# Last attention layer: row maxima of every block from the high parts, four heads at once in row tiles, with scores and maxima in one rotation of six PSUM banks

## The chip, the cores and the metric

The kernel runs on the 8 NeuronCores of one Trainium2 chip. Each core computes one image of the batch and none waits for another. A core has five engines that work side by side, each through its own queue in order: PE (TensorE, matmul; its weight loads are listed as PEld), DVE (VectorE), ACT (ScalarE), POOL (GpSimd) and SP (which here only issues DMAs). They meet through semaphores. PE writes to PSUM alone, which has 8 banks of 128 partitions x 512 floats.

The metric is the device time of the slowest core in microseconds (us), the median of several runs; less is better.

## The reference, cut to what matters

Four attention layers follow one another on `x` of 256 channels x 32 x 32 pixels per image (N = 1024 tokens). The first three are single-head layers and are not touched. The last is:

```python
qkv = (tokens @ w_proj + b_proj).reshape(B, N, NUM_HEADS, 3 * HEAD_DIM)   # 8 heads of 32
q, k, v = jnp.split(qkv, 3, axis=-1)
attn = jnp.einsum('bihd,bjhd->bijh', q, k) * SCALE                        # 32 ** -0.5
attn = jax.nn.softmax(attn, axis=2)                                       # over the keys j
res = jnp.einsum('bijh,bjhd->bihd', attn, v).reshape(B, N, NUM_HEADS * HEAD_DIM)
out = res @ w_out + b_out + tokens
```

The softmax subtracts from each score of a query a value near the largest score of that query. The same value is subtracted for all keys, so it cancels in the quotient: it must keep the exponentials in range and need not be exact.

## The kernel before

The last layer splits q and k (after the projection) into a high part, a matmul type of shortened mantissa, and the low rest. For each head, three pieces of 32 rows (high, low, high against high, high, low) are stacked by DMA to 96 rows, so that one matmul with a contraction over 96 rows gives the full product. A 97th row holds ones on the side of k and the negated maximum of each query on the side of q.

The work is cut into BLK = 4 blocks: 2 groups of 4 heads, each with 2 chunks of 512 queries. A block has 8 steps, one for each tile of 128 keys, so there are 32 steps. In a step PE computes the scores of 4 heads, keys x 512 queries, one PSUM bank each (`score3`, L659), ACT takes their exponentials (L898) into `probs3`, PE weighs the values with those of the step before (`weigh3`, L670, four heads side by side in the columns of the array, all into bank 3), and at every second step from step 4 on it adds the denominators, a pair of steps summed first by POOL (`denominators`, L677, bank 4).

The maxima of a block must be known before its scores. Those of block 0 come from the high parts alone (`first_maxima`, L611): four matmuls with a contraction over 32 rows, each in its own quarter of the array's rows. Those of blocks 1 to 3 come from the stacks: 96 single matmuls of 96 rows (`row_max3`, L631), each followed by a reduction on DVE (L1198) that takes a bank of 512 keys to one column. They run four steps ahead: 4 before step 0, 6 in each of the first six steps, then 4 in each, the last in step 19. When all 32 of a block are reduced, DVE joins the halves (L1204), PE turns the result (`turn_max3`, L638, at the step with `jt == 4`), ACT copies it (L883) and SP places it as the 97th row (L342).

The banks: scores use 0, 1, 2 in turn, maxima 5, 6, 7 in turn; from step 21 on, without maxima, scores have four banks. Bank 3 and bank 4 are for values and denominators. Each engine's order is written out by hand as loops over the steps; there is no scheduler. On PE a step is

```python
                for hd in range(HG):
                    score3(s, hd)
                    for c in maxima[hd:hd + 1]:
                        row_max3(c)
```

then the further maxima, `weigh3(s - 1)`, the denominators, and the turn. On DVE a step is the step's reductions, with one part of the division of the block before (`invert_denominators`, L1222 to L1228) in the steps 3 to 5 of blocks 1 to 3. A score of the next step can start once ACT has read the bank it is given (`ring3_free`), a maximum once DVE has (`max3_done`).

## Time and profile before

| | |
|---|---|
| three runs | 369.81, 369.87, 367.29 us; median 369.81 |
| the profiled execution | 369.2 us; span of its slowest core (core 0) 367.4 us |
| spans of the cores | 363.7 to 367.4 us |
| granted TensorE clock, mean of each core | 0.975 (core 0) to 0.998 |
| PE busy in the span of core 0 | 335.1 us, 91% |
| DVE, ACT, POOL busy | 219.7, 168.3, 156.1 us |
| last layer's steps | from 241.5 us (first maximum of block 1) to 359 us |

The profiled execution is that of the slowest core; the 1.8 us between its span and its time lie around the span. A busy share of the whole span says little of the last layer, which is read from its own stretches: how far apart the matmuls of one line start, and what ended a wait.

### The profile page before, as it was taken

The page shows a single profiled execution, that of the slowest core. Times are in us where ns is not written, and L with a number is a line of the kernel's source. Part 1 is how long each engine was busy: PE and PEld are TensorE (multiplying, and loading weights), DVE is VectorE, ACT ScalarE, POOL GpSimd, SP SyncE. Part 2 cuts the span into 40 slices and gives each one's busy share as a digit, 9 for nine tenths or more (in the row PEclk, how much of TensorE's full clock was granted, in tenths as well). Part 3 has the DMA queues.
Part 4 walks back from the last instruction along what each step waited for, and adds up shares of the span by engine and source line. Part 5 has one row for each costly group of instructions (what it writes and reads, how often), then busy time and mean ns, then how long its engine had stood idle before and what let it go on. Part 6 is the DMA issues. An engine that isn't in the chain of part 4 may idle for free.

```text
span 367.4 us, 4606 instructions; the slowest of 8 cores (363.7 to 367.4 us)
## 1 busy us (share of the span) xinstructions
PE 335.1 (91%) x1776; PEld 231.1 (63%) x1776; DVE 219.7 (60%) x361; ACT 168.3 (46%) x301; POOL 156.1 (42%) x92
## 2 busy tenths in 40 slices
PE   0599999999999999999789988789999999999993
PEld 0478887887888878888468756555454454433331
DVE  0375769743856795546974286759877867701014
ACT  1043365420524652424972315344456657678720
POOL 0110555500005564000991613564555775799920
PEclk9969999999899999999999999979999999999999
DMA  6930000000000000000000043568000000000011
GB/s 105 293 125 2 1 0 2 1 2 0 0 2 0 0 3 1 2 0 0 2 0 2 0 101 92 142 140 201 17 1 2 0 1 2 0 3 1 2 57 57
DMA packets 6438, 12.48 MB, mean 34 GB/s; under 512 B 1584, under 2 KB 1776, under 8 KB 6416
## 3 DMA queue, kind: packets, MB, share of 16 engines
q1 hardware_dynamic: 5792, 11.11, 11.5%
q10 hardware_dynamic: 432, 0.67, 1.1%
q0 software_dynamic: 192, 0.39, 0.5%
q8 instruction: 14, 0.23, 0.3%
q14 instruction: 8, 0.07, 0.1%
HBM read 4.80 MB, written 1.05 MB: 16 GB/s over the span
## 4 chain that ended last, share of the span: by engine, by line
PE 74%; DVE 18%; DMA 4%; ACT 2%; issue 1%; ACTq 0%; POOL 0%
PE banks L366 31%; PE banks L659 9%; PE banks L670 8%; PE banks L631 6%; PE banks L499 4%; PE banks L677 4%; DVE row_max L1100 4%; DVE half_max L1210 4%; DMA small<-in_small 4%; PE banks L446 3%; DVE full_max L1103 2%; DVE half_max L1198 2%; PE banks L697 2%; DVE turned L1111 2%; PE banks L449 1%; PE banks L611 1%
## 5 line engine op out<-in xcount | busy, mean ns | idle before, releaser
L1198 DVE TENSOR_REDUCE half_max<-banks 128x1 f32<-128x512 f32 x96 | 59.8, 681 | 20.3 <-PE banks L631 20.2
L366 PE MATMUL banks<-turned,v_hi 128*128 128x512 f32 x192 | 60.4, 396 | 0.0
L940 POOL TENSOR_TENSOR rden<-den,neg_one 128x1 f32<-128x1 f32 x24 | 13.0, 541 | 91.1 <-ACT probs L797 91.1
L659 PE MATMUL banks<-turned 97*128 97x512 f32 x128 | 49.9, 434 | 0.3 <-ACT h L898 0.3
L942 POOL TENSOR_TENSOR probs<-probs,rden 128x1024 f32<-128x1024 f32 x24 | 45.5, 1895 | 1.9
L631 PE MATMUL banks<-turned 96*128 96x512 f32 x96 | 40.2, 428 | 2.3 <-ACT probs3b L877 1.4
L659 PEld LDWEIGHTS banks<-turned 97*128 97x128 f32 x128 | 24.2, 196 | 28.4 <-issue 11.7
L797 ACT ACTIVATE probs<-banks,bias 128x1024 f32<-128x1024 f32 x24 | 26.8, 1117 | 28.7 <-DVE bias L1104 25.1
L366 PEld LDWEIGHTS banks<-turned,v_hi 128*128 128x128 f32 x192 | 35.1, 188 | 7.4 <-issue 0.7
L1111 DVE TENSOR_TENSOR turned<-banks,turned 128x512 fp32r<-128x512 f32 x48 | 30.8, 683 | 13.4 <-ACT turned L803 13.4
L803 ACT ACTIVATE turned<-banks 128x512 fp32r<-128x512 f32 x48 | 26.4, 596 | 24.3 <-PE banks L499 24.3
L366 PE MATMUL banks<-turned,v_lo 128*128 128x512 f32 x96 | 37.5, 391 | 0.0
L1100 DVE TENSOR_REDUCE row_max<-banks 128x1 f32<-128x1024 f32 x24 | 29.3, 1219 | 7.7 <-PE banks L366 7.0
L499 PE MATMUL banks<-ident_mean,probs 128*128 128x128 f32 x192 | 25.9, 276 | 3.9 <-DVE turned L1111 3.0
L499 PEld LDWEIGHTS banks<-ident_mean,probs 128*128 128x128 f32 x192 | 21.6, 141 | 9.7 <-POOL probs L942 5.6
L1210 DVE TENSOR_REDUCE half_max<-banks 128x2 f32<-128x1024 f32 x16 | 18.8, 1220 | 11.9 <-PE banks L611 11.8
L366 PE MATMUL banks<-h_hi,u_hi 128*128 128x512 f32 x64 | 25.8, 404 | 0.0
L631 PEld LDWEIGHTS banks<-turned 96*128 96x128 f32 x96 | 19.2, 201 | 10.2 <-DVE half_max L1198 4.6
L366 PE MATMUL banks<-h_hi,u_lo 128*128 128x512 f32 x64 | 25.0, 391 | 0.0
L366 PE MATMUL banks<-h_lo,u_hi 128*128 128x512 f32 x64 | 24.9, 389 | 0.0
L1116 DVE SCALAR_TENSOR_TENSOR xa<-banks,o_b,xa 128x512 f32<-128x512 f32 x12 | 9.0, 748 | 21.6 <-PE banks L366 21.6
L366 PEld LDWEIGHTS banks<-turned,v_lo 128*128 128x128 f32 x96 | 18.0, 188 | 3.9
(164 smaller groups left out, 624.0 us busy)
## 6 DMA issues: line engine op xcount, KB each, us to landing
raw<-in_w SPq DMA_DIRECT2D x4, 512.0 KB, 14.4
turned<-u_lo SPq DMA_DIRECT2D x24, 64.0 KB, 2.0
turned<-v_lo SPq DMA_DIRECT2D x12, 128.0 KB, 2.3
turned<-v_hi SPq DMA_DIRECT2D x12, 128.0 KB, 2.3
turned<-u_hi SPq DMA_DIRECT2D x18, 64.0 KB, 2.0
out<-xa SPq DMA_DIRECT2D x4, 256.0 KB, 2.5
raw<-in_w SPq DMA_DIRECT2D x1, 768.0 KB, 15.1
xa<-in_x ACTq DMA_DIRECT2D x1, 512.0 KB, 10.0
```

What stands on the lines that cost most here:

```text
L366: ins = mm(dst, lhs[i], rhs[j], start=first and n == 0, stop=last and n == 2)
L499: ins = nc.tensor.transpose(turn_bank(half)[:, j, :], probs[:, it % PB, tile(half * TCH + j)], ident)
L631: mm(max_bank(c), stacks[g][0][0:ST, ch, hd, tile(t)], stacks[g][1][0:ST, half, hd, :], start=True, stop=True).then_inc(max3_made, 1)
L659: mm(dst, stacks[g][1][0:ST + 1, jt // TCH, hd, tile(jt % TCH)], stacks[g][0][0:ST + 1, ch, hd, :], start=True, stop=True).then_inc(ring3_ ...
L670: ins = mm(banks[D * hd:D * (hd + 1), PV_BANK, :], v3[:, jt, (n // NCH * HG + hd) * D:(n // NCH * HG + hd + 1) * D], probs3[s % PB3][:, hd ...
L797: run(probs[:, it % PB, :], pair(2 * (it % 2)), ACT.Exp, bias=bias[:, it:it + 1], scale=SCALE_C if l < 2 else 1.0, accum_out=den[:, it:it ...
L803: run(turned_half(0, it, half), turn_bank(half), ACT.Copy).then_inc(turned_hi[l], 1)
L942: tt(probs[:, it % PB, :], probs[:, it % PB, :], rden[:, it:it + 1].to_broadcast([P, N]), ALU.mult).then_inc(p_done[l], 1)
L1100: link(nc.vector.tensor_reduce(row_max[:, at], pair(2 * (it % 2)), AX_X, ALU.max))
L1111: tt(turned_half(1, it, half), turn_bank(half), turned_half(0, it, half).bitcast(F32), ALU.subtract).then_inc(turned_lo[l], 1)
L1198: nc.vector.tensor_reduce(half_max[:, n % 2, m // NCH, m % NCH:m % NCH + 1], max_bank(c), AX_X, ALU.max).then_inc(max3_done, 1)
L1210: nc.vector.tensor_reduce(of_heads[:, at:at + 2, t], banks[:, FIRST_BANK + at:FIRST_BANK + at + 2, :], AX_X, ALU.max).then_inc(first_done, 1)
```

## The change

Three things change together.

1. The maxima of blocks 1 to 3 are computed as those of block 0 were: from the high parts, one group of four heads at once in row tiles of 32 rows. 96 single matmuls become 24 groups of four. The 96 reductions on DVE stay, one for each bank.
2. Scores and maxima share the banks 0, 1, 2, 5, 6, 7 as three pairs that rotate by one pair a step. A step's scores take two pairs, its group of maxima the third and the first again. A matmul waits for whoever last used its bank, ACT or DVE (`await_bank`). A group waits for all its four banks before its first matmul.
3. The order: a step's group comes after the scores, the weighing and the denominators, just ahead of the next step's scores. One group is ahead of step 0; steps 1, 3 and 5 have two groups, the other steps up to 19 have one. On DVE a part of the division now stands between the second and the third reduction of a group.

```diff
+        def maxima_before(s):
+            return min((3 * s + 2) // 2, s + LEAD, (BLK - 1) * GROUPS3)
...
+        USES, _pairs = [], PAIRS3          # PAIRS3 = ((0, 1), (2, 5), (6, 7)), LATE3 = (0, 1, 2, 5)
+        for _s in range(-1, STEPS3):
+            _groups = maxima_by(_s) if _s >= 0 else range(maxima_before(0))
+            if _s % NT == ROWS_AT + 1 and 0 < _s // NT + 1 < BLK:
+                USES.append((("rows", _s // NT + 1, 0), _pairs[0][1] if _groups else LATE3[-1]))
+            if _s >= 0:
+                USES += [(("score", _s, hd), (_pairs[0] + _pairs[1])[hd] if _groups else LATE3[hd]) for hd in range(HG)]
+            for _k, _c in enumerate(_groups):
+                USES += [(("max", _c, hd), (_pairs[2] + _pairs[0], _pairs[1] + _pairs[2])[_k][hd]) for hd in range(HG)]
+            if len(_groups) == 1:
+                _pairs = _pairs[1:] + _pairs[:1]
...
+            def await_bank(*use):
+                if TAKEN_FROM[use]:
+                    pe.wait_ge(*use_done(TAKEN_FROM[use]))
+
+            def group_maxima(c):
+                n, t, half = group_of(c)
                 g, ch = n // NCH, n % NCH
...
+                for hd in range(HG):
+                    await_bank("max", c, hd)
+                for hd in range(HG):
+                    rows = slice(D * hd, D * (hd + 1))
+                    mm(max_bank(c, hd), qk3[g][0][0][rows, tile(ch * TCH + t)], qk3[g][1][0][rows, chunk(half)], start=True, stop=True).then_inc(max3_made, 1)
...
             for s in range(STEPS3):
                 n, jt = s // NT, s % NT
-                maxima = list(maxima_by(s))
                 for hd in range(HG):
                     score3(s, hd)
-                    for c in maxima[hd:hd + 1]:
-                        row_max3(c)
-                for c in maxima[HG:]:
-                    row_max3(c)
                 if s:
                     weigh3(s - 1)
                 for k in sum_pairs(s):
                     denominators(k)
+                for c in maxima_by(s):
+                    group_maxima(c)
                 if jt == ROWS_AT and n + 1 < BLK:
                     turn_max3(n + 1)
...
+            def group_maxima(c, of_group):
+                n, t, half = group_of(c)
+                for hd in of_group:
+                    at = hd * TCH + t
+                    dve.wait_ge(max3_made, HG * c + hd + 1)
+                    nc.vector.tensor_reduce(half_max[:, n % 2, at, half:half + 1], max_bank(c, hd), AX_X, ALU.max).then_inc(max3_done, 1)
+                if (c + 1) % GROUPS3 == 0 and hd == HG - 1:
+                    dve.wait_ge(max3_done, HG * (c + 1))
+                    join_halves(n)
```

PE's queue at an ordinary step, steps 8 and 9. L659 is `score3` and L631 `row_max3` before; in the changed file L669 is `score3`, L644 `group_maxima`, L670/L680 `weigh3`, L677/L687 `denominators`. Before:

```order
L659 MATMUL banks<-turned 128x512 [waits ring3_free]
L631 MATMUL banks<-turned 128x512 [waits max3_done]
L659 MATMUL banks<-turned 128x512 [waits ring3_free]
L631 MATMUL banks<-turned 128x512 [waits max3_done]
L659 MATMUL banks<-turned 128x512 [waits ring3_free]
L631 MATMUL banks<-turned 128x512 [waits max3_done]
L659 MATMUL banks<-turned 128x512 [waits ring3_free]
L631 MATMUL banks<-turned 128x512 [waits max3_done]
L670 MATMUL banks<-probs3a,raw 32x512 [waits pv3_copied,ring3_free]
L670 MATMUL banks<-probs3a,raw 32x512 x3
```

and now:

```order
L687 MATMUL banks<-probs3b,ones 32x512 [waits sum3_done]
L687 MATMUL banks<-probs3b,ones 32x512 x3
L644 MATMUL banks<-v_lo,v_hi 128x512 [waits ring3_free,max3_done]
L644 MATMUL banks<-v_lo,v_hi 128x512 x3
L669 MATMUL banks<-turned 128x512 [waits ring3_free] x2
L669 MATMUL banks<-turned 128x512 [waits max3_done] x2
L680 MATMUL banks<-probs3a,raw 32x512 [waits pv3_copied,ring3_free]
L680 MATMUL banks<-probs3a,raw 32x512 x3
```

A score waited only for ACT; now the third and fourth score of a step wait for DVE, for the first two reductions of the group that stands directly ahead of them, and the weighing stands behind those two scores.

PE's queue at the end of step 4, where the maxima of block 1 are turned (L638 before, L651 now). Before:

```order
L670 MATMUL banks<-probs3a,raw 32x512 [waits ring3_free]
L670 MATMUL banks<-probs3a,raw 32x512 x3
L677 MATMUL banks<-h,ones 32x512 [waits sum3_done]
L677 MATMUL banks<-h,ones 32x512 x3
L638 MATMUL banks<-ident_mean,head_max 16x128 [waits ring3_free,head_max_made]
L659 MATMUL banks<-turned 128x512 [waits ring3_free]
```

and now:

```order
L687 MATMUL banks<-h,ones 32x512 [waits sum3_done]
L687 MATMUL banks<-h,ones 32x512 x3
L644 MATMUL banks<-u_lo,u_hi 128x512 [waits ring3_free,max3_done]
L644 MATMUL banks<-u_lo,u_hi 128x512 x3
L651 MATMUL banks<-ident_mean,head_max 16x128 [waits ring3_free,head_max_made]
L669 MATMUL banks<-turned 128x512 [waits ring3_free] x2
L669 MATMUL banks<-turned 128x512 [waits max3_done] x2
```

The turn had the weighing and the denominators between it and the last maximum of its block; now it follows directly on the last group of its block, and the next scores stand behind it. In blocks 2 and 3 the last group of the block comes a step earlier than the turn.

## Rows read from the trace of the kernel before

**Rows 1.** The page's part 1: engine, busy us (share of span), instructions.
```profile
PE 335.1 (91%) x1776; PEld 231.1 (63%) x1776; DVE 219.7 (60%) x361; ACT 168.3 (46%) x301; POOL 156.1 (42%) x92
```

**Rows 2.** Instructions in time, steps 8 to 10: start, duration, engine, line, count [idle before].
```profile
279.02 1.07 PE L670 MATMUL banks<-raw 128*32 128x512 f32 x8
...
280.88 0.50 PE L659 MATMUL banks<-turned 97*128 97x512 f32 x1
...
281.22 0.39 PE L631 MATMUL banks<-turned 96*128 96x512 f32 x1
...
281.65 2.48 DVE L1198 TENSOR_REDUCE half_max<-banks 128x1 f32<-128x512 f32 x4 [1.45 <-PE banks L631]
...
282.62 0.39 PE L631 MATMUL banks<-turned 96*128 96x512 f32 x1
...
282.94 1.07 PE L670 MATMUL banks<-probs3a,raw 128*32 128x512 f32 x8
...
283.94 0.50 PE L659 MATMUL banks<-turned 97*128 97x512 f32 x1
...
286.02 1.07 PE L670 MATMUL banks<-probs3b,raw 128*32 128x512 f32 x8
```

**Rows 3.** Instructions by line, 200 to 370 us: busy, mean ns, idle before.
```profile
L1198 DVE TENSOR_REDUCE half_max<-banks 128x1 f32<-128x512 f32 x96 | 59.8, 681 | 20.3 <-PE banks L631 20.2
L631 PE MATMUL banks<-turned 96*128 96x512 f32 x96 | 40.2, 428 | 2.3 <-ACT probs3b L877 1.4 <-DVE half_max L1198 0.3
```

**Rows 4.** Instructions in time around a group of row tiles in block 0.
```profile
225.28 0.40 PE L366 MATMUL banks<-h_hi,w_qkv_lo 128*128 128x512 f32 x1
...
225.60 0.51 PE L611 MATMUL banks<-u_lo,u_hi 32*128 32x512 f32 x4
...
226.04 0.50 PE L366 MATMUL banks<-h_hi,w_qkv_hi 128*128 128x512 f32 x1
226.14 2.36 DVE L1210 TENSOR_REDUCE half_max<-banks 128x2 f32<-128x1024 f32 x2 [2.57 <-PE banks L611]
```

**Rows 5.** Instructions in time in step 3, where maxima wait for DVE.
```profile
257.27 3.68 DVE L1198 TENSOR_REDUCE half_max<-banks 128x1 f32<-128x512 f32 x6 [0.46 <-PE banks L631]
...
259.21 0.19 PEld L631 LDWEIGHTS banks<-turned 96*128 96x128 f32 x1 [0.41 <-DVE half_max L1198]
259.63 0.16 PEld L670 LDWEIGHTS banks<-raw 128*32 128x32 f32 x8 [0.24 <-issue]
```

**Rows 6.** DVE in time: the join of the halves of block 1.
```profile
263.92 0.19 DVE L1204 TENSOR_REDUCE head_max<-half_max 128x16 f32<-128x32 f32 x1
```

**Rows 7.** Instructions in time, PE and ACT: the turn of block 2.
```profile
294.78 0.38 PE L638 MATMUL banks<-ident_mean,head_max 128*16 128x128 f32 x2
295.09 0.50 PE L659 MATMUL banks<-turned 97*128 97x512 f32 x1
```

**Rows 8.** ACT in time: the copy of block 2's turned maxima.
```profile
295.20 0.27 ACT L883 ACTIVATE u_w_hi<-banks 16x128 fp32r<-16x128 f32 x1 [1.57 <-PE banks L638]
```

**Rows 9.** PE in time, core 0: first maximum, and the weighing in step 1.
```profile
241.54 0.93 PE L631 MATMUL banks<-turned 96*128 96x512 f32 x3 [1.45 <-ACT probs3b L877]
...
251.37 1.07 PE L670 MATMUL banks<-h,raw 128*32 128x512 f32 x8
```

**Rows 10.** Stretches of core 0: busy (x) PE, PEld, DVE, ACT, POOL; PE clock, DMA.
```profile
246.00:248.00 2.00, 2.00 (x6) 1.45 (x5) 1.69 (x3) 0.91 (x2) 0.32 (x1) 0.50 0.88 201
250.00:252.00 2.00, 1.92 (x13) 0.72 (x11) 2.00 (x4) 1.05 (x2) 0.00 (x0) 1.00 0.90 206
```

**Rows 11.** PE in time, core 1: the same two places.
```profile
240.15 0.94 PE L631 MATMUL banks<-turned 96*128 96x512 f32 x3 [1.45 <-ACT probs3b L877]
...
249.00 1.06 PE L670 MATMUL banks<-h,raw 128*32 128x512 f32 x8
```

**Rows 12.** PE in time, core 0: the weighing in steps 7 and 20.
```profile
275.94 1.07 PE L670 MATMUL banks<-probs,raw 128*32 128x512 f32 x8
...
320.83 1.06 PE L670 MATMUL banks<-probs3b,raw 128*32 128x512 f32 x8
```

More of the change, by code:

```diff
@@ L259, in unit_index @@
             return UNITS.index((kind, g, ch))
-        RING = []
-        for _s in range(STEPS3):
-            if _s % NT == ROWS_AT + 1 and _s // NT + 1 < BLK:
-                RING.append(("rows", _s // NT + 1, 0))
-            RING += [("score", _s, hd) for hd in range(HG)]
-        def ring(*use):
-            n = RING.index(use)
-            return n, banks[:, RING_BANK[n], :]
-        def ring_before(use):
-            return max((n + 1 for n in range(use) if RING_BANK[n] == RING_BANK[use]), default=0)
@@ new lines, in build, with ring, use_done @@
+        BANK_OF, TAKEN_FROM, _last = dict(USES), {}, {}
+        for _use, _bank in USES:
+            TAKEN_FROM[_use] = _last.get(_bank)
+            _last[_bank] = _use
+        LAST_ON = {b: _last[b] for b in PROJ_BANKS}
+        RING = [use for use, _ in USES if use[0] != "max"]
+        def ring(*use):
+            return RING.index(use), banks[:, BANK_OF[use], :]
+        def use_done(use):
+            if use[0] == "max":
+                return max3_done, HG * use[1] + use[2] + 1
+            return ring3_free, RING.index(use) + 1
@@ L1253, in _ @@
             for c in range(maxima_before(0)):
-                row_max3(c)
+                group_maxima(c, range(HG))
             for s in range(STEPS3):
                 n, jt = s // NT, s % NT
-                maxima = list(maxima_by(s))
-                for c in maxima[0:2]:
-                    row_max3(c)
-                if n and 0 <= jt - DIVIDE_AT < DIVIDE_PARTS - 1:
+                dividing = n and 0 <= jt - DIVIDE_AT < DIVIDE_PARTS - 1
+                for c in maxima_by(s):
+                    group_maxima(c, range(HG // 2))
+                    if dividing and c == maxima_before(s):
+                        invert_denominators(n - 1, jt - DIVIDE_AT)
+                    group_maxima(c, range(HG // 2, HG))
+                if dividing and not maxima_by(s):
                     invert_denominators(n - 1, jt - DIVIDE_AT)
-                for c in maxima[2:]:
-                    row_max3(c)
             for t in range(CT):
```

62 lines of the change are left out of this document (19 added, 43 removed).

## The prediction

> **What bounds the kernel now.** The page's engine totals come first: PE is busy 91% of the span [rows 1]. That is an average, so I went to the instructions in time inside the last layer [rows 2]. A step with denominators takes 282.94 - 279.02 = 3.92 us from weighing to weighing, one without takes 286.02 - 282.94 = 3.08, a pair 7.00. Inside, PE never stops: the matmuls from 281.22 to 282.62 start 1.40/6 = 0.233 us apart, a weighing holds PE for 1.00 until the next score starts, the first score after it holds it for 0.34, the last matmul before a weighing for 0.32. The denominators add 3.92 - 3.08 = 0.84, say 0.85. DVE's four reductions take 2.48 us and then DVE waits 1.45 for PE. So the ordinary step is bound by PE.
>
> Not all steps are. The steps 0 to 5 carry six maxima each, there DVE sets the pace: six reductions in 3.68 us, 0.60 apart, the last one ending 0.68 after its start. A maximum waits for a bank, its weights start at 259.21, which is 0.06 after the third reduction ended (257.27 + 1.20 + 0.68 = 259.15), and the weighing follows 0.42 later, not 0.32, because the matmul ahead of it came alone [rows 5].
>
> **What is removed and added on PE.** 96 matmuls [rows 3] at 0.233 go, 22.4 us. 24 groups come. What a group costs is seen in block 0, where the same form runs [rows 4]: it starts 0.32 after the matmul ahead (0.09 more than usual) and the next ordinary matmul starts 0.44 after it. Four separate ones would take 0.93. If PE stayed the bound, 24 x 0.49 = 11.8 us would be saved. The Trainium skill ("TensorE: Matmul & The Clock Gate", section "Measured speedup vs the span model") measured 3.07x for four row tiles of 32 rows. By that rule a group would hold PE for 0.93/3.07 = 0.30, an estimate from that page, and the saving would be 15.1 us; the row's 0.44 stays in the sum.
>
> The 96 reductions on DVE stay: nothing is saved there.
>
> **The new wait.** The order of the changed kernel shows the third and fourth score of a step waiting for DVE's reductions of the group directly ahead of them, and the weighing behind these scores. I count from the start of a group:
> - DVE starts at 0.54 (226.14 - 225.60) [rows 4];
> - its second reduction ends 0.60 + 0.68 later, at 1.82;
> - the fourth score starts 0.06 later [rows 5], at 1.88 (ready by PE alone: 0.44 + 0.34 + 2 x 0.233 = 1.25);
> - it came alone, so the weighing starts 0.42 later [rows 5], at 2.30;
> - the next group starts 1.00 later [rows 2], at 3.30, or with denominators at 4.15.
>
> The DVE loop itself (0.54 + 2.48 + 0.06 = 3.08) is ready before that. So a pair takes 7.45 where it took 7.00, although PE's own work in a pair fell to 2.57 + 3.42 = 5.99. ACT is no bound: a score's bank is read long before its next use, and four exponentials fit in any step. The division parts on DVE (at most 0.7) stand behind the second reduction, in steps followed by slack, and cost nothing.
>
> Switching PE from the column tiles of the weighing straight to row tiles is in no row of before. I take it as the switch from column tiles to the full array, 0.15 (the 1.00 less the weighing's own 0.85). The ends are 0 and twice that; it occurs 19 times, so -2.9 to +2.8 us.
>
> **Steps 7 to 20.** From the weighing in step 7 to that in step 20 there are 13 steps, 6 with denominators: 7 x 3.30 + 6 x 4.15 = 48.0 us. Before: 320.83 - 275.94 = 44.9 [rows 12]. **+3.1.**
>
> **Steps 1 to 7.** In steps 1, 3 and 5 two groups follow each other. The second waits for the first's second reduction (1.88); the next step's four scores wait for reductions three to six, the sixth ending at 0.54 + 5 x 0.60 + 0.68 = 4.22; the weighing comes at 4.22 + 0.06 + 0.42 = 4.70, so weighing to weighing takes 5.70. Step 4 has a stall of its own: the turn now stands directly behind the last group of block 1, so it waits for all four reductions (3.02), for the join (0.04 later, 0.19 long [rows 6]) and 0.06: it starts 3.31 after the group. In the old order the weighing, the denominators and two further reductions' time lay between, and it did not wait. The first score follows at 3.62 (0.31 later [rows 7]); the second's bank also holds the turned rows, which ACT copies 0.42 after the turn's start in 0.27 [rows 8], so it starts at 4.06, the fourth at 4.53, the weighing at 4.85. With 1.85 ahead of the group: 6.70 from step 4's weighing to step 5's, where an ordinary step takes 4.15. In blocks 2 and 3 the block's last group comes a step earlier and the turn waits for nothing. Sum: 5.70 + 3.30 + 5.70 + 6.70 + 5.70 + 4.15 = 31.2 us. Before: 275.94 - 251.37 = 24.6 [rows 9, 12]. **+6.7.**
>
> **The start.** Before, 16 maxima had to pass through DVE by the weighing in step 1: 249.00 - 240.15 = 8.85 us after the first maximum on core 1 [rows 11]. Now two groups stand ahead of it: 3.08 from the first to the second, 2.30 from that to the weighing, 5.4 in all. **-3.5.** The groups need no stacks. The first scores do, but the old kernel's first maxima needed stacks too at 241.54 and waited last for ACT. Core 0 took 9.83 there [rows 9], 1.0 more than core 1, with its clock granted at 0.50 (1.2 GHz) [rows 10]; core 1's mean clock over its whole span was 0.998. Since my base is core 0's time, I let the changed kernel pay this 1.0 too.
>
> **From step 20 on** nothing changes in order or banks; the stretch moves as a whole.
>
> **Sum:** -3.5 + 6.7 + 3.1 = +6.3 us on the profiled execution's 369.2 gives **375.5 us**. That execution is 0.6 below the median of the three runs, 369.81; against the median it is 1.5% slower.
>
> **Rivals.**
>
> A. *PE stays the bound* (8%). For it: PE is busy 91%, 11.8 us of its work go, and before the step waited for DVE nowhere after step 7. It needs the third and fourth score to find their banks read, that is DVE 0.6 us earlier than the rows say. The time would be 369.2 - 11.8 = 357.4. By the skill's 3.07x it would be 354.1.
>
> B. *Smaller waits, within 1%* (20%). The Trainium skill ("TensorEngine Tiling (Array Packing)", section "PSUM Bottleneck") holds that after a fourfold speedup the copy out of PSUM may be the bound. As a mechanism here: only the loop of group, four reductions and next group sets the pace, and the scores' waits do not reach the weighing. Worked out from rows: 3.08 without and 3.42 with denominators, so 42.1 us in steps 7 to 20 (-2.8); 5.48 for a double step, 29.6 us in steps 1 to 7 (+5.1); start 4.65 (-4.2); together -1.9, 367.3 us. Against it: the scores stand ahead of the weighing in PE's queue, and each must wait. The other way into this band is my own mechanism with its smallest constants: DVE starting 0.43 after the group, as after an ordinary matmul (281.65 - 281.22) [rows 2], some 22 times (-2.4), and a free switch (-2.9): 370.2 us.
>
> C. *More time at 1.2 GHz* (12%). Core 0's clock fell after PE had waited 1.45 us at 241.54 [rows 9, 10], and one spell cost 1.0. The stall in step 4 is nearly 2.9 us, and at the start PE now does less per us. One or two spells more on the slowest core: 377 to 379.
>
> That the four matmuls do not run side by side is hardly possible after [rows 4], and would change little: a group of 0.93 would still end before the third score's bank is free.
>
> **How the numbers follow.** My forecast's case has 60%, 373.5 to 378. A measurement of this kernel tells about 1% from no change, here 3.7 us: over 373.5 is slower, under 366.1 faster. Case C adds its 12% to slower (72%), B is the 20% within 1%, A the 8% faster. The range runs from the small constants (370.5) to the large switch or two clock spells (379); outside it are A, part of B and a little above, about 2 in 10.
>
> **What would show it.** In the changed profile: the 24 groups start some 0.02 apart inside and DVE starts 0.54 later; the waits list shows scores waiting for the reductions of maxima, about 0.6 us a step; weighings in steps 7 to 20 lie 3.3 and 4.15 apart by turns; one PE gap of nearly 3 us ahead of the first turn inside the steps; the weighing of step 1 comes about 3.5 us earlier than before relative to the first maximum; PE shows idle time in every step up to 19. The forecast falls if pairs take 7.0 or less, which would mean that a reduction frees its bank or a group its result earlier than the rows say, or that the weighing no longer stands behind the last score; and it is too low if the groups follow the weighing by much more than 1.00.

## The result, and the profile after

| | before | after |
|---|---|---|
| runs measured together | 368.55 us median (367.23 to 369.87) | 384.58 us median (383.17 to 387.46) |
| ratio | | 1.043, 95% interval 1.039 to 1.047: slower |
| the profiled execution | 369.2 us, span 367.4 | 385.34 us, span 383.5 (core 6) |
| spans of the cores | 363.7 to 367.4 | 377.2 to 383.5 |
| mean granted clock, by core | 0.975 to 0.998 | 0.942 to 0.964 |

Executions in which some cores, a die or a pair, showed a lower granted clock than the rest are left out of all times and ratios in this document, which leaves none for one kernel further down (e8); single cores outside the slower ones are still read.

The forecast was 375.5 us with a range of 370.5 to 379.0. The sign was right, the size was not: the profiled execution lies 9.8 us above the forecast.

The page of the changed kernel, its totals and the two lines by slices that matter:

```profile
PE 342.3 (89%) x1776; PEld 220.0 (57%) x1776; DVE 219.5 (57%) x361; ACT 168.6 (44%) x301; POOL 155.8 (41%) x92
...
PE   0699999999999999997799898788789999999994
...
PEclk9999999999899999999999999665769999999999
```

PE's busy time *rose*, from 335.1 [rows 1] to 342.3 us, although a group holds PE for half of what four single matmuls did. Work does not grow by being removed; each matmul must have become longer. The third line says where: from the 26th to the 30th slice (240 to 288 us) the granted clock is 5 to 7 tenths.

Now the ordinary step, where the forecast's main term was. Core 6, steps 18 and 19 (start, duration, engine, line, operation [idle before <- releaser]); it is the counterpart of [rows 2]:

```profile
318.80 1.06 PE L680 MATMUL banks<-probs3b,raw 128*32 128x512 f32 x8
...
319.80 0.51 PE L644 MATMUL banks<-v_lo,v_hi 32*128 32x512 f32 x4
...
320.24 1.94 PE L669 MATMUL banks<-turned 97*128 97x512 f32 x4
320.33 2.48 DVE L1208 TENSOR_REDUCE half_max<-banks 128x1 f32<-128x512 f32 x4 [0.82 <-PE banks L644]
...
322.10 1.07 PE L680 MATMUL banks<-h,raw 128*32 128x512 f32 x8
...
322.99 1.04 PE L687 MATMUL banks<-raw,ones 128*32 128x512 f32 x8
...
323.96 0.51 PE L644 MATMUL banks<-v_lo,v_hi 32*128 32x512 f32 x4
```

Group to weighing 322.10 - 319.80 = 2.30, weighing to group 1.00 without denominators and 1.86 with them, weighing to weighing 3.30. DVE starts 0.53 after the group. Those are the forecast's numbers to 0.01. The four scores hold PE for 1.13 us when they wait for nothing (0.34 + 2 x 0.233 + 0.32, from [rows 2]); here the weighing follows 1.86 after the first of them (322.10 - 320.24), because the third and the fourth wait for DVE: 0.73 us of waits in a step. The group holds PE for 0.44 as in [rows 4], and its switch out of the column tiles costs the 0.15 that was assumed.

The same core in step 4, where block 1's maxima are turned:

```profile
266.84 1.94 PE L680 MATMUL banks<-probs3a,raw 128*32 128x512 f32 x8
...
268.55 1.93 PE L687 MATMUL banks<-h,ones 128*32 128x512 f32 x8
...
270.42 0.61 PE L644 MATMUL banks<-u_lo,u_hi 32*128 32x512 f32 x4
...
271.06 2.48 DVE L1208 TENSOR_REDUCE half_max<-banks 128x1 f32<-128x512 f32 x4 [3.79 <-PE banks L644]
273.57 0.19 DVE L1214 TENSOR_REDUCE head_max<-half_max 128x16 f32<-128x32 f32 x1
273.81 0.39 PE L651 MATMUL banks<-ident_mean,head_max 128*16 128x128 f32 x2 [2.79 <-DVE head_max L1214]
```

The stall ahead of the turn is there, 2.79 us, with the turn 3.39 after the group (forecast 3.31). But the weighing's eight matmuls take 1.94 and not 1.06: PE runs at 1.2 GHz (granted clock 0.50). The stretches of core 6 (width; busy us of PE, PEld, DVE, ACT, POOL with counts; granted clock; DMA share; GB/s):

```profile
240.00:252.00 12.00, 8.55 (x34) 3.04 (x33) 6.51 (x11) 5.50 (x10) 8.00 (x4) 0.72 0.71 162
252.00:264.00 12.00, 10.34 (x40) 3.31 (x40) 7.44 (x13) 4.45 (x8) 4.72 (x2) 0.57 0.44 103
264.00:276.00 12.00, 9.21 (x34) 3.38 (x34) 5.93 (x11) 3.32 (x7) 2.33 (x1) 0.64 0.01 2
276.00:288.00 12.00, 10.44 (x44) 3.10 (x43) 5.70 (x10) 3.52 (x8) 4.52 (x1) 0.65 0.00 0
288.00:300.00 12.00, 11.27 (x63) 3.77 (x66) 8.69 (x15) 8.33 (x17) 6.93 (x2) 1.00 0.00 1
```

The clock has two levels here, 0.50 and 1.00 (1.2 and 2.4 GHz). A mean of 0.72 over 12 us is then 12 x 0.28/0.5 = 6.7 us at the low one; the four stretches make 6.7 + 10.3 + 8.6 + 8.4 = 34 us. The same sum for core 0 of the kernel before, with the clock of 0.72 in its first such stretch and 1.00 in the three after, gives 6.7. From 288 us on the changed kernel is at full clock.

The ledger, with "weighing s" for the start of the values' matmuls in step s:

| stretch | before, core 0 | forecast | after, core 6 |
|---|---|---|---|
| weighing 1, us into the span | 251.37 | 247.9 | 247.86 |
| weighing 1 to 7 | 24.6 | 31.2 | 41.09 |
| weighing 7 to 20 | 44.9 | 48.0 | 48.1 |
| weighing 20 to the end | 46.6 | unchanged | 46.5 |

The whole miss is in one line, and it is 9.9 us. Step by step on core 6, from weighing 1 on: 7.06, 4.77, 7.15, 9.30, 6.63 and 6.18 us, where the forecast had 5.70, 3.30, 5.70, 6.70, 5.70 and 4.15: between 0.9 and 2.6 more in every one. Other cores took 39.0 to 41.3 for these six steps and 48.1 for the thirteen after.

### The profile page after: what moved, and what is told of

Same layout as the page of the kernel before. It is cut to its first block, busy times and chain, and to the rows that moved or that the text cites. A ratio compares the mean times of both kernels' runs of the same rounds, so it can differ in the third digit from the quotient of the medians.

```text
span 383.5 us, 4652 instructions; the slowest of 8 cores (377.2 to 383.5 us)
## 1 busy us (share of the span) xinstructions
PE 342.3 (89%) x1776; PEld 220.0 (57%) x1776; DVE 219.5 (57%) x361; ACT 168.6 (44%) x301; POOL 155.8 (41%) x92
## 4 chain that ended last, share of the span: by engine, by line
PE 69%; DVE 23%; DMA 4%; ACT 2%; issue 1%; ACTq 0%; POOL 0%
PE banks L378 30%; PE banks L680 9%; PE banks L669 8%; DVE half_max L1208 7%; PE banks L687 4%; PE banks L511 4%; DVE row_max L1108 4%; DVE half_max L1220 4%; DMA small<-in_small 4%; PE banks L644 3%; PE banks L458 3%; DVE full_max L1111 2%; PE banks L708 2%; DVE turned L1119 2%; PE banks L461 1%
## 5 line engine op out<-in xcount | busy, mean ns | idle before, releaser
L1208 DVE TENSOR_REDUCE half_max<-banks 128x1 f32<-128x512 f32 x96 | 59.5, 682 | 38.5 <-PE banks L644 38.5
L669 PE MATMUL banks<-turned 97*128 97x512 f32 x128 | 53.3, 503 | 3.0
L669 PEld LDWEIGHTS banks<-turned 97*128 97x128 f32 x128 | 24.1, 207 | 34.0 <-DVE half_max L1208 18.7
L805 ACT ACTIVATE probs<-banks,bias 128x1024 f32<-128x1024 f32 x24 | 26.8, 1117 | 28.7 <-DVE bias L1112 25.1
L906 ACT ACTIVATE probs<-banks 128x512 f32<-128x512 f32 x28 | 14.8, 602 | 9.9 <-PE banks L669 9.8
L992 POOL TENSOR_TENSOR probs3b<-probs3b,h 128x2048 f32<-128x2048 f32 x3 | 13.7, 4557 | 12.3 <-PE banks L680 11.7
```

Source lines behind the costliest of these rows:

```text
L669: mm(ring("score", s, hd)[1], stacks[g][1][0:ST + 1, jt // TCH, hd, tile(jt % TCH)], stacks[g][0][0:ST + 1, ch, hd, :], start=True, stop=T ...
L805: run(probs[:, it % PB, :], pair(2 * (it % 2)), ACT.Exp, bias=bias[:, it:it + 1], scale=SCALE_C if l < 2 else 1.0, accum_out=den[:, it:it ...
L1208: nc.vector.tensor_reduce(half_max[:, n % 2, at, half:half + 1], max_bank(c, hd), AX_X, ALU.max).then_inc(max3_done, 1)
```

## The experiments

**Theory.** The chain of waits is as forecast; the missing 9.9 us is the low clock, and the clock is low because PE has too little to do between the waits of steps 0 to 6 (pairs of groups, the turn, the start). **Rivals.** The waits themselves are longer than forecast in these steps (another bank, DMA traffic of the stacks, which takes a share of 0.71 and 0.44 in the first two stretches above); or the row tiles as such bring the clock down; or the whole loss is the new order's waits, and the clock only colours them.

All results first. Each ratio is to the kernel before on the same chip. The stretches are of the profiled execution; two figures are the ends over its cores.

| kernel | median or range, us | ratio to before (95%) | weighing 1 to 7 | 7 to 20 | 20 to 31 |
|---|---|---|---|---|---|
| before | 368.6 | 1 | 24.6 | 44.9 | 28.7 |
| the change | 384.6 | 1.043 (1.039 to 1.047) | 39.0 to 41.3 | 48.1 | 28.7 |
| e1_turn_later | 380.8 | 1.032 (1.029 to 1.036) | 34.9 to 36.7 | 48.1 | 29.5 |
| e2_singles_there | 383.1 | 1.038 (1.034 to 1.043) | 33.4 to 38.8 | 48.6 | 28.7 |
| e3_half_reduce | 369.6 | 1.003 (1.001 to 1.006) | 27.0 to 34.0 | 41.4 | 28.7 |
| e4_filler | 380.5 | 1.035 (1.028 to 1.041) | 35.7 to 37.4 | 48.1 | 28.7 |
| e5_one_each | 370.5 to 372.5 | 1.008 (1.005 to 1.011) | 22.7 to 23.7 | 48.1 | 31.3 |
| e6_cover | 367.3 to 368.6 | 0.998 (0.994 to 1.001) | 21.4 to 22.7 | 43.5 | 32.8 |
| e7_old_four_each | 365.4 to 368.1 | 0.993 (0.988 to 0.998) | 20.3 | 45.2 | 30.4 |
| e8_later_filler | none | none | 29.5 on cores 0, 5 | 48.1 | 29.5 |
| e9_cover_fill | 364.0 to 365.8 | 0.990 (0.984 to 0.996) | 20.2 | 43.5 | 32.8 |
| e10_old_fill | 366.8 to 368.2 | 0.998 (0.989 to 1.007) | 20.3 | 45.2 | 30.3 |

### e1_turn_later: the turn one step later

```diff
-ROWS_AT = 4
+ROWS_AT = 5
```

> The changed kernel with one number altered: the turn of a block's maxima comes one step later (step 5 of a block instead of 4), so that in block 1 it no longer stands directly behind the last group of its block. Theory L (too little matmul work in the steps 0 to 6 brings TensorE's clock down to 1.2 GHz, and the low clock lengthens the chain of waits): the stall ahead of the first turn goes, 2.5 us at the full clock and more at the low one, so 379 to 382 us against 384.6; weighing of step 1 to weighing of step 7 falls from 41.1 to 36 to 38 us. Rival D (the early steps are long because the stacks' DMA traffic slows engines until some 258 us; clock only a bystander): 2.5 us less, 382, and the steps after 258 us lie 5.70 and 3.30 apart. Steps 7 to 20 stay at 48.0 us under both.

It came to 380.8 us, 3.8 less than the change; the stall itself was forecast at 6.70 - 4.15 = 2.5. The six steps fell from 39.0 to 41.3 down to 34.9 to 36.7, and in the end of the layer 0.8 came back, since the turn of the last block is now later as well. So taking the stall away gave more there than the stall was long, 4 to 5 us, and the time at 1.2 GHz fell with it, to 20 to 27 us a core. The stall was priced at its length only, and it costs the clock after it too. Most of the low time stays, though.

### e2_singles_there: four single matmuls in the place of each group

The order, the banks and the waits are those of the change; each group is computed from the stacks by four matmuls of 96 rows as before.

```diff
+                if c % GROUPS3 == 0:
+                    pe.wait_ge(*stack_of("q", g, ch))
...
-                    rows = slice(D * hd, D * (hd + 1))
-                    mm(max_bank(c, hd), qk3[g][0][0][rows, tile(ch * TCH + t)], qk3[g][1][0][rows, chunk(half)], start=True, stop=True).then_inc(max3_made, 1)
+                    mm(max_bank(c, hd), stacks[g][0][0:ST, ch, hd, tile(t)], stacks[g][1][0:ST, half, hd, :], start=True, stop=True).then_inc(max3_made, 1)
```

> The changed kernel, its order and its banks, but the maxima of blocks 1 to 3 are again single matmuls of 96 rows from the stacks (four in a row where the group stood). PE has 24 x 0.49 = 11.8 us more work. Theory L: this work lies inside the waits for DVE, so the step from 7 to 20 still takes 48 us (the fourth score waits for the second reduction, which starts no later than before), and the greater activity keeps the clock at 2.4 GHz longer in steps 0 to 6: 372 to 380 us, faster than the changed kernel in spite of more work. Rival (PE's work decides, the waits are second): slower than the changed kernel by up to 12 us, 385 to 396. Rival R (the form in row tiles itself costs something that rows of block 0 did not show): steps 7 to 20 shorter than 48.0 us.

In time, core 1, an ordinary step:

```profile
306.09 1.19 PE L648 MATMUL banks<-turned 96*128 96x512 f32 x4
306.62 2.48 DVE L1212 TENSOR_REDUCE half_max<-banks 128x1 f32<-128x512 f32 x4 [1.09 <-PE banks L648]
307.12 1.35 PE L673 MATMUL banks<-turned 97*128 97x512 f32 x4
...
308.40 1.06 PE L684 MATMUL banks<-probs3b,raw 128*32 128x512 f32 x8
```

A group now holds PE for 307.12 - 306.09 = 1.03 us instead of 0.44. The 13 groups in steps 7 to 19 make 7.7 us more PE work, and the stretch grew by 0.5 (48.1 to 48.6): the group to the weighing is 2.31 as before. In this order PE's work lies inside DVE's, so the row tiles save next to nothing (0.5 us here); the order alone costs what was lost there. Without any row tile in these steps the kernel is nearly as slow as the change, 383.1 us against 384.6, and the clock still falls: 7 to 24 us a core at 1.2 GHz from 236 to 300 us, where the change has 27 to 34. So row tiles are not needed for the fall, while the added work on PE went with less of it; that row tiles do not force it is seen in e5 and e8.

In steps 1 to 3 the fuller PE kept its clock on core 1, and there the steps took 5.70, 3.30 and 5.70 us, the forecast's numbers exactly. Then comes step 4 with the stall of the turn. Its stretches:

```profile
252.00:256.00 4.00, 3.84 (x19) 1.68 (x17) 3.18 (x6) 2.07 (x4) 1.05 (x1) 1.00 0.67 156
260.00:264.00 4.00, 2.40 (x16) 0.80 (x8) 2.32 (x5) 0.18 (x1) 0.00 (x0) 1.00 0.00 0
264.00:268.00 4.00, 3.50 (x14) 1.45 (x14) 0.41 (x2) 2.32 (x5) 0.00 (x0) 0.50 0.01 2
```

Full clock with a DMA share of 0.67 in the first; in the second PE is idle for 1.6 of 4 us, still at full clock; in the third the clock is down, with next to no DMA. This speaks against the rival of DMA traffic: steps were exact under it and long without it. My expectation of 372 to 380 us was nevertheless missed, because I had counted on the clock to hold past the turn. On all other cores there was a spell of low clock before step 4 too, between 240 and 256 us, and again one from the turn on.

### e3_half_reduce: reductions of half the columns

The maxima then leave out half of the keys; the kernel only serves to price DVE.

```diff
-                    nc.vector.tensor_reduce(half_max[:, n % 2, at, half:half + 1], max_bank(c, hd), AX_X, ALU.max).then_inc(max3_done, 1)
+                    nc.vector.tensor_reduce(half_max[:, n % 2, at, half:half + 1], max_bank(c, hd)[:, 0:CH // 2], AX_X, ALU.max).then_inc(max3_done, 1)
```

> The changed kernel, but each reduction of blocks 1 to 3 reads only the first 256 of its bank's 512 keys, so the maxima leave out half of the keys. Theory W (the third and fourth score wait for DVE's first two reductions, and that wait sets the step): a reduction takes some 0.35 us, the banks are read in time, and a step falls to PE's own work, 2.57 and 3.42 us; weighing of step 7 to that of step 20 takes 38.5 to 40 us instead of 48.1; with shorter early steps the whole is 360 to 368 us. If the waits were for something else (ACT, the switch to row tiles), these 13 steps would stay above 45 us.

In time, core 0:

```profile
307.38 0.51 PE L644 MATMUL banks<-v_lo,v_hi 32*128 32x512 f32 x4
307.82 1.40 PE L669 MATMUL banks<-turned 97*128 97x512 f32 x4
307.91 1.42 DVE L1208 TENSOR_REDUCE half_max<-banks 128x1 f32<-128x256 f32 x4 [2.20 <-PE banks L644]
...
309.15 1.07 PE L680 MATMUL banks<-probs3a,raw 128*32 128x512 f32 x8
310.14 0.51 PE L644 MATMUL banks<-v_lo,v_hi 32*128 32x512 f32 x4
```

Four half reductions take 1.42 us, so they end about 0.34 apart and the second is done some 0.74 after the first began. The forecast's chain gives 0.54 + 0.74 + 0.06 + 0.42 + 1.00 = 2.76 for a step, and 310.14 - 307.38 is 2.76. With denominators it was 3.63; 7 x 2.76 + 6 x 3.63 = 41.1 against 41.4 measured. (My expectation was 38.5 to 40, too low: the chain through the fourth score still sets the step, and I had not worked it out for this kernel.) DVE's second reduction sets the step: that is now shown by changing it alone. The total fell by 15 us. Of that 6.7 lies in steps 7 to 20 and 7 to 14 in steps 1 to 7, where cores 1 and 6 still had some 27 us of low clock and took 34.0, and the five with 7 to 10 us took 27.0 to 28.6. The whole was expected at 360 to 368 us and took 369.6. Even this kernel, with half of the reductions' work gone, was not faster than before.

### e4_filler: matmuls without use inside the waits

26 matmuls of 96 rows into the bank of the denominators, which is unused until step 4, were put where PE waits in steps 0 to 3 (the expectation counts 27). No other engine waits for them, but what stands behind them in PE's queue does.

```diff
+            def fill(times):
+                for _ in range(times):
+                    mm(banks[:, DEN_BANK, :], stacks[0][1][0:ST, 0, 0, 0:P], stacks[0][0][0:ST, 0, 0, :], start=True, stop=True)
...
+                if c == 1:
+                    fill(2)
+                elif c - 1 in [maxima_before(s) for s in range(SUM_AT) if len(maxima_by(s)) == 2]:
+                    fill(5)
...
+                if s < SUM_AT and (TAKEN_FROM["score", s, hd] or ("",))[0] == "max":
+                    fill(2 if s and len(maxima_by(s - 1)) == 2 else 1)
```

> The changed kernel with 27 idle-time matmuls in steps 0 to 3: of the scores' form, into the denominators' bank, which nothing uses before step 4, one or two ahead of each score that waits for DVE and two or five ahead of a group that waits. At the full clock they fit into the waits. Theory L: the clock stays at 2.4 GHz in steps 1 to 3, weighing of step 1 to that of step 4 takes 14.7 to 15.5 us (19.0 in the changed kernel on its slowest core), and the time falls by 4 to 6 us to 379 to 381, although PE has more work. Rival D or any theory in which the clock is only a bystander: no change or slower by up to 3 us, since these matmuls can only stand in the way.

More work, less time: 380.5 us, 4.1 less than the change. The two ratios' intervals still touch (1.028 to 1.041 and 1.039 to 1.047); the six steps do not, with 35.7 to 37.4 us against 39.0 to 41.3 over the cores. Cores 0, 6 and 7 kept 2.4 GHz until 259 to 262 us. On core 0 the steps from weighing 1 on took 6.40, 3.29, 5.68 and then 9.05, 6.79, 6.18: the forecast's 3.30 and 5.70 in the second and third at full clock, and nearly the change's lengths again from step 4 on, where no filler stands and the turn stalls. The first is 0.7 longer than the forecast's 5.70 at full clock: from its second group to the weighing PE works without a pause, so the fillers there are longer than the wait. The stretches of core 0:

```profile
248.00:252.00 4.00, 3.89 (x19) 2.52 (x17) 4.00 (x7) 1.71 (x3) 3.55 (x1) 1.00 0.89 203
264.00:268.00 4.00, 1.22 (x10) 0.40 (x6) 2.67 (x5) 0.00 (x0) 0.00 (x0) 0.88 0.00 0
268.00:272.00 4.00, 4.00 (x18) 1.30 (x16) 0.00 (x0) 2.40 (x5) 0.00 (x0) 0.57 0.01 2
```

The same 4 us of core 0 in the change itself (which is some 2 us further on in its steps):

```profile
248.00:252.00 4.00, 3.90 (x16) 0.99 (x15) 2.53 (x5) 2.39 (x4) 1.93 (x1) 0.55 0.88 203
```

The DMA share is the same, 0.89 and 0.88; the clock is 1.00 and 0.55. This also warns of a reading: the busy share, 3.9 of 4 us in both, does not tell a full PE from a slow one; the clock's column does.

### e5_one_each: the groups spread evenly

Two groups ahead of step 0 instead of one, then one in each step up to 21 and never two; the turn in step 6; the pairs of banks rotated from another start.

```diff
-LEAD = 4
+LEAD = 2
...
-PAIRS3, LATE3, PROJ_BANKS = ((0, 1), (2, 5), (6, 7)), (0, 1, 2, 5), (6, 7)
+PAIRS3, LATE3, PROJ_BANKS = ((6, 7), (0, 1), (2, 5)), (0, 1, 2, 5), (6, 7)
...
-ROWS_AT = 4
+ROWS_AT = 6
...
-            return min((3 * s + 2) // 2, s + LEAD, (BLK - 1) * GROUPS3)
+            return min(s + LEAD, (BLK - 1) * GROUPS3)
```

> The changed kernel with its groups spread evenly: two groups ahead of step 0, one in every step up to 21 (no step with two), the turn in step 6 of a block, the pairs of banks started one place further round. The chain of a step is unchanged (3.30 and 4.15). Theory L (stalls bring the clock down, the low clock lengthens the chain): no step has more than some 0.7 us of waits, as the steps 7 to 19 had at the full clock, so the clock holds from step 1 or 2 on and the weighing of step 1 to that of step 7 takes 21.5 to 24 us (41.1 in the changed kernel); steps 20 and 21 now hold groups and cost 1.2 us more each; the whole is 370 to 373 us. If the low clock has another cause that lies in this time of the program (the stacks' transfers, the phase of the run), some 25 us of low clock remain and the time is 374 to 378.

370.5 to 372.5 us, some 13 less than the change. Every step has its row tiles and its waits of two reductions, with 3.30 us from step 2 on and 48.1 in steps 7 to 20. Core 0:

```profile
240.00:252.00 12.00, 10.47 (x36) 4.25 (x40) 8.82 (x16) 5.72 (x12) 6.21 (x3) 0.58 0.89 204
252.00:264.00 12.00, 11.37 (x69) 3.52 (x61) 7.96 (x13) 6.77 (x14) 6.81 (x3) 1.00 0.23 53
264.00:276.00 12.00, 11.59 (x72) 3.98 (x68) 7.93 (x14) 7.06 (x14) 8.95 (x2) 1.00 0.00 1
```

10 us of low clock at the start (12 x 0.42/0.5), none after: with ordinary steps alone the clock, once it is up, stays up, and the row tiles in them do not bring it down; with the double steps and the stall of the change it did not stay up. Steps 1 to 7 fell from some 41 to 22.7 us, part of which is only moved, since later steps took over groups (20 to 31: 28.7 to 31.3).

### e6_cover: independent work between a group and the reuse of its banks

In e5, and in every even step that has a group, the weighing goes between the second and the third score; the denominators go behind the group.

```diff
+                between = s and s % 2 == 0 and maxima_by(s)
                 for hd in range(HG):
                     score3(s, hd)
-                if s:
+                    if between and hd == 1:
+                        weigh3(s - 1)
+                if s and not between:
                     weigh3(s - 1)
-                for k in sum_pairs(s):
-                    denominators(k)
                 for c in maxima_by(s):
                     group_maxima(c)
...
+                for k in sum_pairs(s):
+                    denominators(k)
```

> As the kernel with evenly spread groups, and PE's order covers the waits: in an even step the weighing stands between the second and the third score, in the steps with denominators these stand behind the group instead of ahead of it. So between a group and the score that takes its first bank lie 0.85 to 1.0 us of other work. Theory W (wait of the third and fourth score for DVE): a pair takes some 6.65 us instead of 7.45 (before: 7.00), weighing of step 1 to step 7 20 us, of step 7 to step 20 43.5 to 45 us; without low clock 365 us, faster than the kernel before by about 1%; with a few us of low clock at the start 366 to 367. Rival: more switches between column tiles and the full array cost more than the 0.25 us each that I count, then 369 or more.

In time, core 0, two steps:

```profile
300.31 0.51 PE L644 MATMUL banks<-v_lo,v_hi 32*128 32x512 f32 x4 [0.29 <-DVE half_max L1211]
...
300.75 1.06 PE L687 MATMUL banks<-raw,ones 128*32 128x512 f32 x8
...
301.75 1.20 PE L669 MATMUL banks<-turned 97*128 97x512 f32 x4
...
302.88 1.06 PE L680 MATMUL banks<-probs,raw 128*32 128x512 f32 x8
303.87 0.51 PE L644 MATMUL banks<-v_lo,v_hi 32*128 32x512 f32 x4
304.31 0.73 PE L669 MATMUL banks<-turned 97*128 97x512 f32 x2
304.41 2.49 DVE L1211 TENSOR_REDUCE half_max<-banks 128x1 f32<-128x512 f32 x4 [1.10 <-PE banks L644]
...
304.97 1.06 PE L680 MATMUL banks<-raw 128*32 128x512 f32 x8
...
305.96 0.73 PE L669 MATMUL banks<-turned 97*128 97x512 f32 x2
...
307.00 0.51 PE L644 MATMUL banks<-v_lo,v_hi 32*128 32x512 f32 x4 [0.30 <-DVE half_max L1211]
```

The scores no longer wait. Two steps take 307.00 - 300.31 = 6.69 us: 3.56 bound by PE, and 3.13 by DVE's four reductions, for which the next group waits 0.30. Before it was 7.00 and in the change 7.45. Steps 7 to 20 take 43.5 us, 1.4 less than before; 0.6 of this is only the mark, since the weighing of an even step now stands two scores earlier (between weighings in the same place, 7 to 19, it is 42.2 before and 41.4 here). The whole comes out even with before, at 367.3 to 368.6 us, where 366 to 367 had been expected with some low clock. Steps 1 to 7 take 3.2 us less than before and 7 to 19 take 0.8 less, but 19 to 31 take 3.5 more (31.4 and 34.9): steps 20 and 21 now have groups, and the turn of the last block comes later. The low clock at the start (some 10 us on most cores) stays as well; what it costs is seen in e9.

### e7_old_four_each: the even spread in the kernel before

No row tiles: the single matmuls of before, 8 maxima ahead of step 0, then 4 in each step, the turn in step 6.

```diff
-MAX_FIRST = 4
+MAX_FIRST = 8
...
-            return min(MAX_FIRST + (STEP_MAX + 2) * s, STEP_MAX * (s + LEAD), (BLK - 1) * SINGLES)
+            return min(MAX_FIRST + STEP_MAX * s, (BLK - 1) * SINGLES)
...
+                if jt == ROWS_AT and n + 1 < BLK:
+                    turn_max3(n + 1)
                 if s:
                     weigh3(s - 1)
```

> The kernel before (single maxima of 96 rows, scores and maxima by turns), with maxima spread evenly: 8 ahead of step 0 and 4 in each step up to 21 instead of 4, then 6 in six steps; the turn in step 6 of a block, ahead of the weighing. Theory: the steps 1 to 4 were bound by DVE at 4.13 us and fall to 3.08, so weighing of step 1 to step 7 takes 20.5 us instead of 24.6; steps 20 and 21 gain four maxima each and cost 0.95 us more each; 366 to 367 us against 368.8, faster by 0.5%. Rival (DVE is not what paces those steps): same or slower by 1 to 2 us.

A ratio of 0.993 (0.988 to 0.998): the even spread gives the old kernel a little too, much less than the 3.4% between the change and e5. It had less to lose: its low clock is some 7 us on core 0, as before (the other cores have 3 to 7 us, where before five of the eight had none).

### e8_later_filler: e1 and e4 together

```diff
-ROWS_AT = 4
+ROWS_AT = 5
...
+                if c == 1:
+                    fill(2)
```

> The changed kernel with both earlier edits: the turn one step later, and matmuls in the waits of steps 0 to 3. Theory L: the stall that brought the clock down in step 4 is gone as well as the gaps ahead of it, so low clock stays only where step 5's double group leaves gaps; weighing of step 1 to step 7 takes 29 to 32 us (recurrence at the full clock: 28.7), and the time is 374 to 377 us, less than with either edit alone (380.8, 380.5). If the two edits acted on the same few us they would not add, and it stays at 379 to 380.

There is no time to compare. But cores 0 and 5 of the profiled execution had no 1.2 GHz at all in these steps. Core 5:

```profile
240.00:252.00 12.00, 10.47 (x52) 5.85 (x53) 8.93 (x15) 6.14 (x12) 9.46 (x4) 1.00 0.77 178
252.00:264.00 12.00, 11.61 (x68) 4.54 (x66) 8.27 (x14) 5.79 (x11) 4.94 (x2) 1.00 0.37 87
264.00:276.00 12.00, 9.43 (x54) 3.31 (x50) 9.31 (x16) 5.64 (x12) 4.53 (x1) 1.00 0.00 1
```

Their steps from weighing 1 on are 6.39, 3.30, 5.69, 4.17, 5.79 and 4.15 (core 0), in sum 29.5 us. Cores 1, 4, 6 and 7 of the same execution had 10.3 us at 1.2 GHz, and took 31.9 to 32.0. The forecast's working gives 5.70 + 3.30 + 5.70 + 4.15 + 5.70 + 4.15 = 28.7 for this order (step 4 without the stall); 0.7 of the rest is the first step, where the fillers were longer than the wait. The same order without fillers, e1, took 34.9 to 36.7. The order and the waits are the same in both, so the difference of 5.4 to 7.2 us is that of the clock: the rival in which the clock only colours the waits falls here. This is the cleanest sight of the cause: with the clock held, five of the six steps lie within 0.1 us of the forecast's working, and the sixth is longer by its fillers.

### e9_cover_fill: e6 with 15 fillers at the start

```diff
+            def fill(times):
+                for _ in range(times):
+                    mm(banks[:, DEN_BANK, :], w_qkv3[0][:, 0, 0, 0:P], h_hi[:, 0, chunk(0)], start=True, stop=True)
...
+                fill((0, 5, 3)[c] if c < 3 else 0)
...
+                if (s == 0 and hd) or (s in (1, 3) and hd > 1):
+                    fill(1)
```

> As the kernel whose order covers the waits (e6), with 15 matmuls of 128 x 512 into the still unused denominators' bank inside the waits at the start: 5 between the two groups ahead of step 0, 1 ahead of three scores of step 0 and of two scores of steps 1 and 3, 3 ahead of step 0's group. Theory L: in e6 every core had 10 to 14 us at 1.2 GHz from 238 us on, and here most keep 2.4 GHz; the first maxima to the weighing of step 4 gets 1 to 2.5 us shorter, 365.5 to 367 us, faster than the kernel before by 0.6 to 1%. If the low clock there follows from the wait for ACT ahead of the first group alone, which stays, it does not change: 368 us as e6.

364.0 to 365.8 us, ratio 0.990 (0.984 to 0.996): the best kernel of this study, a point estimate of 1.0% faster than before. Core 0 of e6 and, below it, of e9 in the same stretches:

```profile
240.00:244.00 4.00, 3.29 (x12) 1.69 (x12) 3.71 (x7) 2.17 (x4) 3.09 (x1) 0.50 0.89 205
244.00:248.00 4.00, 4.00 (x16) 1.38 (x16) 2.48 (x4) 2.06 (x4) 0.00 (x0) 0.50 0.89 203
```

```profile
240.00:244.00 4.00, 3.84 (x17) 2.15 (x16) 4.00 (x8) 1.75 (x4) 3.93 (x2) 1.00 0.90 205
244.00:248.00 4.00, 3.95 (x25) 1.58 (x23) 3.07 (x5) 2.64 (x5) 0.00 (x0) 1.00 0.90 204
```

PE does 42 matmuls instead of 28 in the same 8 us, fillers among them. No core of the profiled execution had a low clock in steps 0 to 6, and weighing 1 to 7 takes 20.2 us, 1.2 less than on the cores of e6 with some 10 us of it.

### e10_old_fill: e7 with one filler ahead of each of maxima 3 to 11, counted from 0

```diff
+                if MAX_BANKS <= c < maxima_before(1):
+                    fill(1)
```

> As the old kernel with its maxima spread evenly (e7), with one matmul into the unused denominators' bank ahead of each of the maxima 3 to 11, which wait for DVE at 0.60 us apiece. Theory L: the 3 to 7 us at 1.2 GHz near 241 to 249 us, which every core of e7 had, shrink on some cores; worth up to 1.0 us, the price of such a spell on core 0 of the kernel before: 365.5 to 366.5 us. If the spell follows from the wait ahead of the first maximum alone, it stays as e7 (about 366.2) or is 0.2 to 1 us slower by the extra matmuls.

366.8 to 368.2 us, ratio 0.998 (0.989 to 1.007): no difference from before that these runs can tell, and above the 365.5 to 366.5 expected. In the profiled execution the low spell at the start was gone on core 3, 3.4 us on cores 4 and 5, and still some 7 us on others. Whether the kernel before could gain as much as e9 did from e6 stays open, and so does whether e9 is truly better than e7: they ran on different chips and their intervals overlap. From weighing 1 to 31 e9 took 96.5 us and e7, without row tiles, 95.9; what e9 has ahead lies at the start, 7.75 us from the first maxima to weighing 1 on core 0 against 11.06.

## Why the prediction was right or wrong

**PE's own savings: right, and worth nothing.** The group's 0.44 us was measured again (319.80 to 320.24); a group of 0.30, the estimate by the 3.07x of the Trainium skill ("TensorE: Matmul & The Clock Gate", section "Measured speedup vs the span model"), was not seen. e2 shows that the time on PE hardly mattered in this order: 0.5 us for 7.7 us of work.

**The new wait: right.** 3.30 and 4.15 in steps 7 to 20, 48.0 forecast and 48.1 measured on all cores. e3 confirms it by changing the reduction alone, and e6 by putting work between. Rival B fell with it: the weighing does stand behind the waiting scores.

**The assumed switch of 0.15: right**, so neither end of the bound from -2.9 to +2.8 us came about.

**The start: right** in the place of weighing 1 (247.9 and 247.86). The first group to the second is 3.09 (forecast 3.08); the second to the weighing took 2.86 and not 2.30, at low clock. So the low clock cost 0.6 there, not the 1.0 that was put in. That the place came out to 0.04 us is luck: the first group on core 6 started at 241.91, 0.4 later than the first maximum on core 0 before [rows 9], and the two misses cancel.

**Steps 1 to 7: the step that failed.** The waits were right wherever the clock was full (e2 core 1, e4 core 0, e8 cores 0 and 5). (The sum of the waits is 31.2 - 24.6 = 6.6, not the +6.7 of the forecast.) The step with the stall, 6.70, was at full clock in no run; but in e3, where five cores had it at full clock, the same working with reductions of half the columns gives 5.64 and 5.71 to 5.74 was measured. What was mis-sized is the term for the low clock, case C with "one or two spells" at 1.0 us each, 12% of the chance, and in the forecast itself the single 1.0 of the kernel before. Measured: 34 us at 1.2 GHz on the slowest core, 29.6 of them between weighing 1 and 7 (mean clock 0.64 over 41.09 us), and 9.9 us lost there. That is 0.33 us for each us at the low clock: PE's part of a step doubles (a weighing holds it for 1.87 instead of 1.00), DVE's part does not. The forecast looked at single long waits, and at one such wait in [rows 9, 10]. That wait, 1.45 us ahead of the first maximum, stands on core 1 too [rows 11], which had no 1.2 GHz, so it could not by itself give the price of a wait. The forecast had the numbers that make PE idle for nearly half of a double step (5.70 us, with the 2.57 of an ordinary step's work and one group more, about 3.0) and did not draw the conclusion. It also priced the stall of the turn at its length only; without it, e1 gained more in these steps than that length.

The Trainium skill ("TensorE: Matmul & The Clock Gate", section "A second HAM failure mode: psum-queue depth-cycling") describes a kernel whose PE is idle for moments between groups of matmuls that cycle through PSUM banks, often enough for the clock to swing between its two levels. Those words fit this trace: waits of 0.4 to 2.8 us for banks and for the join of the maxima, and spells at 0.50 on core 6 at 243.4 to 250.2, 253.6 to 270.7, 274.1 to 277.5 and 280.9 to 287.7 us. Read for the prediction, it could have made case C a larger one than 2 us.

**The sign** came out because two terms, the +3.1 as measured and the +6.7 as the waits at full clock, were right and outweigh the -3.5 of the start; it did not rest on the clock. The range failed because its upper end was built from two spells of the smallest price seen.

What is shown: that the clock is low in steps 0 to 6, that work put into the waits brings it back and the time down, and that step lengths at full clock are the forecast ones within 0.1 us. What stays open: how much idle time, in what pattern, brings the clock down. Cores that run the same program differ (27.0 and 34.0 us in e3 for the same steps), and steps of 3.30 us with 2.57 of PE work held the clock in e5.

## What to carry to other kernels

Where an edit makes PE wait more, price the wait twice: once by its length, and once by what PE's own work costs at half clock for as long as the waits go on; an even spread of the work, or matmuls without use in the gaps, can be worth more than the edit. A faster producer gains nothing if the next instructions in its queue need the very banks that it has just filled: put independent work (here the weighing, e6) between the two, and only then does the saving on PE show, 7.00 to 6.69 us a pair of steps; the kernel as a whole was then still only level with before. And compare the clock's column and the duration of one kind of instruction (a weighing of 1.06 or of 1.94 us), not the busy share: PE's busy time rose here as its work fell.

## What was not expected of the hardware

- With waits of 0.4 to 2.8 us at the start and in the six steps behind it, the granted clock was at 0.50 for 34 of 48 us on core 6 (240 to 288 us), with PE busy in 80% of that time by its records.
- 26 matmuls without use made the kernel 4.1 us shorter (e4), and e9, which is e6 with 15 of them, took some 3 us less than e6, on another chip.
- Steps of 3.30 us with 0.7 of waits did not lower the clock (e5 after 252 us). With the double steps it fell on every core of the change, e1, e2 and e4, though not on cores 0 and 5 of e8.
- The switch from column tiles straight to row tiles costs 0.15 us, as much as that to the full array.
